# Row sums of the next graph: three quarters of each row block are added by accumulating DMAs, ScalarE sums the remaining 512 columns

### What is the reference?

```python
def _normalize_adj(adj):                       # adj: (8, 2048, 2048) float32
    deg = jnp.sum(adj, axis=-1)
    dinv = jnp.power(deg + EPS, -0.5)
    return dinv[:, :, None] * adj * dinv[:, None, :]

def _gcn(x, adj_norm, W, b, act):
    z = jnp.einsum('bij,bjf->bif', adj_norm, x)
    z = jnp.einsum('bif,fo->bio', z, W) + b
    return act(z) if act is not None else z
...
h = _gcn(x, adj_norm, W1, b1, jax.nn.relu) + x
h = _gcn(h, adj_norm, W2, b2, jax.nn.relu) + h
h = _gcn(h, adj_norm, W3, b3, None) + h
...
e = jnp.einsum('bjl,bkl->bjk', h @ A, h)       # attention, on the same adj
e = e + jnp.swapaxes(e, 1, 2)
attention = jnp.where(adj > 0, e, NEG)
attention = jax.nn.softmax(attention, axis=1) * adj
h_prime = jax.nn.relu(jnp.einsum('bij,bjk->bik', attention, h))
```

### Which lines change?

A row block is now cut into four quarters of 512 columns. SyncE loads the first quarter into one of four buffers; GpSimd issues three DMAs that add the second, third and fourth quarter to it, each waiting for the one before on that buffer. ScalarE sums the 512 columns that are left, once per row block. GpSimd issues the folds of three groups of four row blocks ahead of its first bias add, and those of the fourth group ahead of its third.

```diff
-DEG_PARTS = 2
-PART = N // DEG_PARTS
-DEG_UNITS = DEG_PARTS * T
+FOLDS = 4
+PART = N // FOLDS
+ROW_BUFS = 4
+ROW_GROUPS = T // ROW_BUFS
+FOLD_GROUPS_BEFORE_BIAS = (3, 0, 1, 0)
...
-SUMMED_BY = {u: DEG_UNITS * (i + 1) // len(SUM_AT) for i, u in enumerate(SUM_AT)}
+SUMMED_BY = {u: T * (i + 1) // len(SUM_AT) for i, u in enumerate(SUM_AT)}
...
         def load_rows(sp, b):
-            for d in range(DEG_UNITS):
-                t, h = d // DEG_PARTS, d % DEG_PARTS
-                if t > 0:
-                    sp.wait_ge(s_deg, DEG_UNITS * b + d - DEG_PARTS + 1)
-                sp.dma_start(deg_rows[:, h], adj[b + 1, t * P:(t + 1) * P, h * PART:(h + 1) * PART]
-                             ).then_inc(s_rows[h], 16)
+            for t in range(T):
+                if t >= ROW_BUFS:
+                    sp.wait_ge(s_deg, T * b + t - ROW_BUFS + 1)
+                sp.dma_start(deg_rows[:, t % ROW_BUFS], adj[b + 1, t * P:(t + 1) * P, 0:PART]
+                             ).then_inc(s_rows[t % ROW_BUFS], 16)
+
+        def fold_rows(pool, b, j):
+            for k in range(1, FOLDS):
+                for i in range(ROW_BUFS):
+                    t = j * ROW_BUFS + i
+                    if k == 1:
+                        pool.wait_ge(s_rows[i], 16 * (ROW_GROUPS * b + j + 1))
+                    else:
+                        pool.wait_ge(s_fold[i], 16 * (FOLDS - 1) * (ROW_GROUPS * b + j) + 16 * (k - 1))
+                    nc.gpsimd.dma_start(deg_rows[:, i], adj[b + 1, t * P:(t + 1) * P, k * PART:(k + 1) * PART],
+                                        accum_op=ALU.add).then_inc(s_fold[i], 16)
...
-        def sum_rows(act, b, d):
-            t, h = d // DEG_PARTS, d % DEG_PARTS
-            act.wait_ge(s_rows[h], 16 * T * b + 16 * (t + 1))
-            nc.scalar.activation(deg_rows[:, h], deg_rows[:, h], ACT.Copy,
-                                 accum_out=deg_part[:, t, h:h + 1]).then_inc(s_deg, 1)
+        def sum_rows(act, b, t):
+            i, j = t % ROW_BUFS, t // ROW_BUFS
+            act.wait_ge(s_fold[i], 16 * (FOLDS - 1) * (ROW_GROUPS * b + j + 1))
+            nc.scalar.activation(deg_rows[:, i], deg_rows[:, i], ACT.Copy,
+                                 accum_out=deg_part[:, t:t + 1]).then_inc(s_deg, 1)
...
         def pool_layers(pool, b, end, more):
+            folded = 0
             for u in range(NU):
                 if u in BIAS_AT:
                     g = BIAS_AT.index(u)
+                    if more:
+                        for _ in range(FOLD_GROUPS_BEFORE_BIAS[g]):
+                            fold_rows(pool, b, folded)
+                            folded += 1
```

More of the change, by code:

```diff
@@ L182, in gnn_kernel @@
         feat = sb("feat", [P, T, P], F32, blk[0])
-        deg_rows = sb("deg_rows", [P, DEG_PARTS, PART], F32, blk[1])
+        deg_rows = sb("deg_rows", [P, ROW_BUFS, PART], F32, blk[1])
         xs_hi = sb("xs_hi", [P, T, P], F32R, blk[2])
@@ L217, in gnn_kernel @@
         bias = sb("bias", [P, L + 1, P], F32, place((L + 1) * P * 4))
-        columns = sb("columns", [P, 14 + 8 * T], F32, place((14 + 8 * T) * 4))
+        columns = sb("columns", [P, 14 + 7 * T], F32, place((14 + 7 * T) * 4))
         taken = [0]
@@ L227, in gnn_kernel @@
         gb = cols(1)
-        deg_part = cols(DEG_PARTS * T).rearrange("p (t h) -> p t h", h=DEG_PARTS)
+        deg_part = cols(T)
         deg, root, newton, dinv = cols(T), cols(T), cols(T), cols(T)
@@ L253, in gnn_kernel @@
         s_x = [sem(f"s_x{i}") for i in range(2)]
-        s_rows = [sem(f"s_rows{s}") for s in range(DEG_PARTS)]
+        s_rows = [sem(f"s_rows{s}") for s in range(ROW_BUFS)]
+        s_fold = [sem(f"s_fold{s}") for s in range(ROW_BUFS)]
         s_deg = sem("s_deg")
@@ L607, in degrees @@
         def degrees(dve, b):
-            dve.wait_ge(s_deg, DEG_UNITS * b + DEG_UNITS)
-            nc.vector.scalar_tensor_tensor(out=deg[:], in0=deg_part[:, :, 0], scalar=EPS, in1=deg_part[:, :, 1],
-                                           op0=ALU.add, op1=ALU.add).then_inc(s_dsum, 1)
+            dve.wait_ge(s_deg, T * b + T)
+            nc.vector.tensor_scalar(deg[:], deg_part[:], EPS, None, ALU.add).then_inc(s_dsum, 1)
         def first_degrees(dve):
```

### Where does the old version spend its time?

How to read it: one execution, slowest core, us unless ns; L and a number is a source line. 1 busy time by engine, 2 the same in 40 slices (tenths; PEclk the granted TensorE clock), 3 DMA queues, 4 the chain that set the end, 5 groups by cost and what they waited for, 6 DMA issues and landing times.

```text
span 2378.8 us, 26276 instructions
## 1 busy us (share of the span) xinstructions
PE 2222.1 (93%) x8422; PEld 1475.3 (62%) x8422; DVE 1840.1 (77%) x2755; ACT 1591.6 (67%) x2414; POOL 595.5 (25%) x231
## 2 busy tenths in 40 slices
PE   5799999999999999999999999999999999999997
PEld 2366665666666665666657666576666666567664
DVE  3577788877797788976889778887789778798754
ACT  0277776777757686687766777677775777755474
POOL 2101261013700155001640016201270014600164
PEclk8899999999999999999999999999999999999999
DMA  9614375443755348443673446544284434740001
GB/s 199 129 66 152 113 168 132 147 154 92 178 125 167 125 124 174 117 154 112 157 169 115 153 126 157 141 140 151 86 194 118 161 133 113 170 107 1 21 26 41
DMA packets 382297, 303.84 MB, mean 128 GB/s; under 512 B 25680, under 2 KB 349392, under 8 KB 382160
## 3 DMA queue, kind: packets, MB, share of 16 engines
q1 hardware_dynamic: 364880, 294.29, 47.1%
q10 hardware_dynamic: 17280, 7.87, 1.5%
HBM read 276.89 MB, written 25.17 MB: 127 GB/s over the span
## 4 chain that ended last, share of the span: by engine, by line
PE 67%; DVE 12%; ACT 7%; DMA 6%; issue 4%; SPq 3%; POOL 1%; DVEq 0%; POOLq 0%; ACTq 0%
PE ps_z L967 16%; PE ps_z L855 10%; PE ps_z L862 7%; PE ps_z L864 7%; PE ps_z L866 7%; DMA deg_rows<-in_adj_dram 5%; PE ps_e L951 4%; PE ps_e L953 4%; PE ps_e L955 4%; DVE a_lo L661 4%; PE ps_e L877 3%; ACT deg_rows L423 3%; SPq L364 3%; ACT a_hi L467 2%; DVE prob L789 2%
## 5 line engine op out<-in xcount | busy, mean ns | idle before, releaser
L661 DVE TENSOR_TENSOR a_lo<-adj_t,a_hi 128x1024 fp32r<-128x1024 f32 x576 | 696.9, 1232 | 166.5 <-ACT a_hi L467 165.4
L467 ACT ACTIVATE a_hi<-adj_t 128x1024 fp32r<-128x1024 f32 x512 | 532.8, 1052 | 256.2 <-PE ps_z L866 247.0
L1001 POOL TENSOR_TENSOR prob<-prob,adj_t 128x2048 f32<-128x2048 f32 (+1 forms) x128 | 479.0, 3742 | 258.0 <-ACT prob L577 258.0
L862 PE MATMUL ps_z<-a_hi,xs_lo 128*128 128x512 f32 x1152 | 425.6, 451 | 78.6 <-DVE a_lo L661 68.7
L967 PE MATMUL ps_z<-prob,h_norm 128*128 128x512 f32 x1024 | 459.6, 593 | 11.9 <-issue 10.6
L864 PE MATMUL ps_z<-a_hi,xs_hi 128*128 128x512 f32 x1152 | 360.3, 394 | 0.0
L866 PE MATMUL ps_z<-a_lo,xs_hi 128*128 128x512 f32 x1152 | 357.8, 392 | 0.0
L855 PE MATMUL ps_z<-adj_t,xs_full 128*128 128x512 f32 x768 | 354.0, 592 | 0.0
L862 PEld LDWEIGHTS ps_z<-a_hi,xs_lo 128*128 128x128 f32 x1152 | 204.7, 190 | 202.0 <-issue 141.9
L990 POOL TENSOR_TENSOR feat<-feat,bias 128x512 f32<-128x512 f32 x32 | 51.5, 1609 | 1106.4 <-DVE xs_lo L646 1106.4
L967 PEld LDWEIGHTS ps_z<-prob,h_norm 128*128 128x128 f32 x1024 | 192.9, 189 | 215.7 <-issue 206.3
(11 more groups left out here) (85 smaller groups left out, 2193.9 us busy)
## 6 DMA issues: line engine op xcount, KB each, us to landing
deg_rows<-in_adj_dram SPq DMA_DIRECT2D x224, 512.0 KB, 4.2
stage<-in_adj_dram SPq DMA_DIRECT2D x896, 128.0 KB, 3.2
first<-in_adj_dram SPq DMA_DIRECT2D x64, 256.0 KB, 7.6
feat<-in_x_dram SPq DMA_DIRECT2D x64, 128.0 KB, 3.6
x_dram<-feat SPq DMA_DIRECT2D x32, 256.0 KB, 2.3
h_dram<-h_rows SPq DMA_DIRECT2D x40, 192.0 KB, 2.1
h_in<-h_dram ACTq DMA_DIRECT2D x120, 64.0 KB, 3.2
x_back<-x_dram SPq DMA_DIRECT2D x40, 192.0 KB, 2.8
```

What stands on the lines that cost most here:

```text
L467: nc.scalar.activation(a_hi[BUFFER[u]][:], half_columns(t, h), ACT.Copy).then_inc(s_hi_act, 1)
L661: nc.vector.tensor_tensor(a_lo[BUFFER[u]][:], half_columns(t, h), a_hi[BUFFER[u]][:].bitcast(F32), ALU.subtract).then_inc(s_lo, 1)
L862: nc.tensor.matmul(ps_z[g], xs_lo[:, t], chunk_of_unit(hi, g), start=t == 0, stop=False)
L1001: nc.gpsimd.tensor_tensor(r, r, adj_t[:, t, cols], ALU.mult).then_inc(s_prob, 1)
```

### What were the times without the change?

| | before |
|---|---|
| time, median of 3 runs | 2384.92 us (2383.43 to 2386.96) |
| profiled execution: time; span | 2380.55 us; 2378.8 us |
| TensorE busy | 2222.1 us (93%) |
| VectorE busy | 1840.1 us (77%) |
| ScalarE busy | 1591.6 us (67%) |
| GpSimd busy | 595.5 us (25%) |
| row sums on ScalarE (L423) | 235.7 us in 224 instructions |
| granted TensorE clock, mean | 0.987 of full speed |

### Faster or slower?

The edit cost 5.7% of the run time.

The changed kernel takes 2519.49 us (median of 4 runs, 2516.28 to 2524.72) against 2385.94 us for the kernel before in the same comparison: a ratio of 1.0571, 95% interval 1.0546 to 1.0596. It is 133.6 us slower.

A forecast was written before the change was run, and what follows sets the result against it. TensorE, busy for 93% of the span, was taken as the bound, so at most 38.6 us could return. Losing 9 us against 5.5 us saved in seven graphs adds 25 us: 2410 us predicted, range 2355 to 2470.

The forecast's parts named there:

- the row sums cost the kernel 38.6 us: TensorE's loss to row sums: 5.5 us in each of seven graphs, 38.6 us the most that can come back.
- the load of 4.67 us on the chain of the kernel before: Round trip of a load between sums: 4.67 us on the chain while ScalarE waits, part of the 38.6 us.
- a group's first sum waits for a load and two folds in series: At each next group of four row blocks, GpSimd's in-order issue puts load and two folds first, about 12.5 us.
- a fold takes 3.5 us with its share of issue: Price of one adding DMA on GpSimd's queue: 3.5 us including its issue share; no row priced an accumulating DMA.
- the whole series 12.5 us: Before a group's first sum: load some 3 us, two folds at 3.5 us, 2 to 3 us of further issues.
- the schedule leaves 6 us between two sums: ScalarE's next sum is asked for after 3.4 units, 6 us, against the series of about 12.5 us.
- ScalarE's lead hides 3.5 us of the wait: ScalarE runs ahead of TensorE, hiding about 3.5 us of each 6.5 us wait; TensorE loses about 3 us.
- the forecast 6.5: Wait at the next group's first sum: 6.5 us, from a 12.5 us series against 6 us of schedule.
- there are three such waits in a graph: Between the four groups of a graph, TensorE loses about 3 us three times, 9 us per graph.
- a wait costs TensorE no more than its length: TensorE's loss per wait was taken as the unhidden part, about 3 us, with no term for the clock.
- 25 us over the kernel before: Net over seven graphs: 9 us lost against 5.5 us saved, 3.5 us more per graph, 25 us in all.
- a fold lands as fast as a store of 2.3 us: Opposite case: series shrinks to 9 us, ScalarE's lead covers it, about 2355 us; faster by over 0.2% had 0.34.

### Why was the prediction wrong?

The main cause of the 133.6 us is that adding DMAs (the folds), which land late, stand in series ahead of ScalarE's sums. Before the first sum of a group of four row blocks come a load and two folds, one after the other: 16.9 us at the second group of the third graph, where the layers, with the folds left out, sum a row block every 6.04 us. A fold landed in 5.9 us (median of 336). While ScalarE waited it made no `a_hi`, and TensorE ran out of work. With the folds left out the kernel took 2341.96 us, with folds that copy instead of adding (4.0 us each) 2418.42 us, with two adding folds per row block 2376.86 us, with all three 2519.49 us.

- That the row sums cost the kernel 38.6 us, and that no more can come back: this held. With the folds left out it became 37.05 us faster. One reading beside it did not hold: the load of 4.67 us on the chain of the kernel before was said to pass while ScalarE waits, but ScalarE made three `a_hi` and a sum meanwhile, and the sum that needed the load, at 756.87 us, had waited only 0.63 us. ScalarE's timeline, kernel before:

```profile
756.87 1.06 ACT L423 ACTIVATE deg_rows<-deg_rows 128x1024 f32<-128x1024 f32 x1 [0.63 <-DMA deg_rows<-in_adj_dram]
```

- That the change makes the kernel slower, since a group's first sum waits for a load and two folds in series: this held. The chain shows a load and two folds, 3.19, 7.06 and 5.52 us long. The first of the two was the second fold of the group's first block, issued behind the first fold of the fourth block, and not that fold itself.
- That a fold takes 3.5 us with its share of issue, and the whole series 12.5 us: this is the step that failed most. The only prices at hand were a store of 256 KB (2.3 us) and a load of 512 KB (4.2 us), neither of which adds. Folds landed in 5.9 us, and the series took 16.9 us. The adding is what the price lacked: over the same 88.10 MB the adding queue took 21.2% of the DMA engines' span of 2517.6 us (165 GB/s if they did nothing else), the copying one 11.4% of 2417.3 (320 GB/s). With half the bytes per fold, but as many packets and issues, folds landed in 3.9 us and the kernel took 2415.91 us. With folds that copy, at 4.0 us each, it took 2418.42 us, near the 2410 us forecast.
- That the schedule leaves 6 us between two sums, and that ScalarE's lead hides 3.5 us of the wait: both were off, and by luck they nearly cancel. ScalarE stood at the first sum of the second group 2.5 us after the last sum of the first, because it had run ahead. It waited 14.45 us instead of the forecast 6.5. Its lead hid 7.4 us of that: TensorE idled for 7.02 us, where 3 us had been forecast. What is left of the difference, 4 us, is about what the series was too short.
- That there are three such waits in a graph: ScalarE waited four times in the third graph, 27 times in the seven graphs. The sum left out the first group, whose load starts only when the output of the graph before has left the same bytes; ScalarE waited 11.82 us there in the third graph. Three of the four left TensorE idle for long (4.09, 7.02 and 7.72 us), the one of 4.83 us for 0.45 us, so the count of three came out there by luck.
- That a wait costs TensorE no more than its length: the sum put the clock at nothing, and this failed too. The granted clock was 0.50 (1.2 GHz) in the 5 us after one of the long waits, where TensorE had been busy for 0.93 of 7.90 us. With the same matmuls TensorE's busy time rose by 36.7 us, about a quarter of the loss. The kernel before had 1.00 around its own short waits (742 to 770 us).

Together: 25 us over the kernel before were forecast, 133.6 us measured. The direction and the series were right; what failed are the price of a fold, and with it the length of the series, and the clock, which was left out. The forecast gave 0.34 to a faster kernel, for the case that a fold lands as fast as a store of 2.3 us; none landed in under 4.1 us.

The order group by group was not by itself what made it slow. With the folds issued block by block in overlapping steps, so that no block stood behind a whole group, the kernel took 2530.65 us, and a row block needed 7.52 us on average in the third graph, where the kernel without folds sums one every 6.04 us. The DMA engines were 75% busy there: GpSimd still waited, in program order, for a landing in each step. Another order, or more than four buffers, was not run.

How much of a fold's 5.9 us is its own, and how much comes of several in flight, the traces show. In the changed kernel five folds had no other fold in flight beside them and landed 4.2 to 4.3 us after the start of their issue (one at 809.27 us in the third graph). With the folds issued in steps, the last fold of each graph had no other DMA of the kernel in flight beside it; six of these seven landed in 4.1 to 4.2 us, one in 5.4. Two folds that copy and had no other DMA of the kernel beside them landed in 3.2 us each. So adding took about 1 us more than copying for a transfer by itself, and 1.9 us more in the medians (5.9 and 4.0 us), with up to four in flight.

The Trainium skill, "DMA: Bandwidth & Descriptors", section "Anatomy of one DMA — SWDGE (gpsimd) path", fits a DMA issued by GpSimd as about 2.0 us and 1 us more for each 436 KB. By that fit of the Trainium skill a transfer of 256 KB takes 2.6 us, an estimate. The copies that were alone in flight agree with it, if the 0.54 us of their issue are taken off their 3.2 us. The copies in company (4.0 us) and the adding DMAs (5.9 us, and 4.2 us alone with an issue of 0.86 us) took longer, and there the measurement decides.

SyncE's loads of 256 KB landed in 2.9 us without folds and in 3.9 us beside them. The Trainium skill, "DMA: Bandwidth & Descriptors", section "SWDGE vs HWDGE vs iDMA", says that DMAs of different issuing engines run on the same 16 DMA engines and interleave; the trace agrees.

### What carries over to other kernels?

Work that moves from a compute engine to DMAs is paid in latency: count the transfers in series between "buffer free" and "data ready", price each by one of its own kind, with as many in flight as there will be, and compare the sum with the pace at which the data is consumed. Here 16.9 us in series stood against a row block every 6.04 us. Another order of issue moved the delay without removing it (2530.65 us); one transfer less in series removed most of it (2376.86 us). A wait that is long enough to drain the buffers ahead of TensorE can cost more than its length: here the granted clock was 0.50 over the 5 us behind one.

### What did the runs show of the hardware?

Adding in a DMA took nearly twice the DMA engines' time of copying for the same bytes (21.2% of 2517.6 us against 11.4% of 2417.3 us). Alone in flight, an adding DMA of 256 KB landed in about 4.2 us and a copying one in 3.2 us. Adding came with 144 packets for a fold of 256 KB instead of 80 (48384 and 26880 over 336 DMAs) and 0.86 us of issue on GpSimd instead of 0.54. After an idle stretch of 7.02 us the granted TensorE clock was 0.50 over the next 5 us.
